# The recurrence of a Mamba-style layer with routed experts: each engine's step reordered, link by link, and z projected two sequences ahead

## The edit

The steps of all engines are reordered, and no arithmetic is changed. On VectorE, `choose` and `positions`, which stood together ahead of `gated`, are set apart, `norm` is cut into `residual` and `statistics` and put behind `gated`, and the splitting of expert weights moves ahead of `turn`. On TensorE the scores are computed a step earlier (`scores(k+1)`), z is projected for `k+2`, and the squares' sums and output projection are done for `k` instead of `k-1`. The sums of squares move to another PSUM bank, the masked distances get a second buffer, and four extra matmuls (`hold_clock`) stand in most steps; the counts of filler matmuls in the prologue change.

```diff
@@ -113,7 +113,7 @@
         U = sb("U", [P, 4, L])
         V = sb("V", [P, 4, L])
         R = sb("R", [P, 2, 4, L])
-        D2 = sb("D2", [P, H, P])
+        D2 = sb("D2", [P, 2, H, P])
         E = sb("E", [P, H, 3, P])
         Pm = sb("Pm", [P, H, 3, P])
         yg = sb("yg", [P, 2, L])
@@ -199,7 +199,7 @@
         Sb = ps[:, 2:6, 0:3 * P]
         Yb = ps[:, 6, :].rearrange("p (c t) -> p c t", c=2)
         Mb = ps[:, 7, :]
-        ssqP = ps[:, 7, L:L + 2]
+        ssqP = ps[:, 6, 0:2]
         Hb = ps[:, 2:6, :]
         Ob = [ps[:, q, 0:2 * P].rearrange("p (s d) -> p s d", s=2) for q in (0, 6)]
         Tb = [ps[:, q, :] for q in (7, 1)]
@@ -467,12 +467,12 @@
 
             def distances(b):
                 pool.wait_ge(s_D[b % 4], 16 * (b // 4) + 16)
-                if b > 0:
-                    pool.wait_ge(s_E, 8 * b)
+                if b > 1:
+                    pool.wait_ge(s_E, 8 * (b - 1))
                 gp.affine_select(out=Db[b % 4][:, :, 0, :], in_=Db[b % 4][:, :, 0, :], compare_op=ALU.is_ge,
                                  fill=-FAR, base=0, pattern=[[0, H], [1, P]],
                                  channel_multiplier=-1).then_inc(s_Dm, 1)
-                gp.affine_select(out=D2[:, :, :], in_=Db[b % 4][:, :, 1, :], compare_op=ALU.is_ge,
+                gp.affine_select(out=D2[:, b % 2, :, :], in_=Db[b % 4][:, :, 1, :], compare_op=ALU.is_ge,
                                  fill=-FAR, base=0, pattern=[[0, H], [1, P]],
                                  channel_multiplier=-1).then_inc(s_Dm, 1)
 
@@ -509,14 +509,16 @@
                             in_=rows[:, b % 4, c, j, :], in_offset=None).then_inc(s_xg[b % 4], 16)
 
             def step(k):
-                if live(k, -1):
-                    rms_rows(k - 1)
-                if live(k, 1):
-                    distances(k + 1)
+                if live(k, 2):
+                    if k < 0:
+                        pool.wait_ge(s_Em, EM)
+                    rotate(k + 2)
                 if live(k, -1):
                     ln_rows(k - 1)
+                if live(k, 0):
+                    rms_rows(k)
                 if live(k, 2):
-                    rotate(k + 2)
+                    distances(k + 2)
                 if live(k, -1):
                     low_part(k - 1)
                 if live(k, -2):
@@ -531,9 +533,9 @@
                         in_=yr[:, r % 4, s, :], in_offset=None,
                         bounds_check=2 * T - 1, oob_is_err=False).then_inc(s_yk[r % 4], 16)
 
+            distances(0)
             rotate(0)
             steps(step)
-            rms_rows(NSEQ - 2)
             ln_rows(NSEQ - 2)
             rms_rows(NSEQ - 1)
             ln_rows(NSEQ - 1)
@@ -628,7 +630,7 @@
                     act.wait_ge(s_rat, 2)
                 for h in range(H):
                     ac.activation(E[:, h, 0:2, :], Db[b % 4][:, h, :, :], ACT.Exp, bias=pA[:, 2 * b, h:h + 1]).then_inc(s_E, 1)
-                    ac.activation(E[:, h, 2, :], D2[:, h, :], ACT.Exp, bias=pA[:, 2 * b + 1, h:h + 1]).then_inc(s_E, 1)
+                    ac.activation(E[:, h, 2, :], D2[:, b % 2, h, :], ACT.Exp, bias=pA[:, 2 * b + 1, h:h + 1]).then_inc(s_E, 1)
 
             def add_eps(b):
                 act.wait_ge(s_ssq, b + 1)
@@ -677,22 +679,23 @@
                 ac.mul(w2p[:, bass.ds(e, 1), :, 0, :].rearrange("p o c d -> p (o c) d"), raw2, WS).then_inc(s_wh, 1)
 
             def step(k):
-                if live(k, -1):
-                    squares(k - 1)
-                if live(k, 1):
-                    tanh_z(k + 1)
-                if live(k, -1):
-                    add_eps(k - 1)
                 if live(k, 1):
                     exponentials(k + 1)
                     keep_x(k + 1)
+                if live(k, 0):
+                    squares(k)
+                if live(k, 2):
+                    tanh_z(k + 2)
+                if live(k, 0):
+                    add_eps(k)
                 if live(k, -1):
                     normal_rows(k - 1)
                     copy_x1T(k - 1)
                 if live(k, -2):
                     lay_rows(k - 2)
-                if live(k, 1):
-                    split_high(k + 1)
+                if k < 0:
+                    split_high(0)
+                split_high(k + 2)
                 if k == 2:
                     bias_high()
 
@@ -736,13 +739,11 @@
                 if routed(n):
                     routed_result(n, par)
 
+            tanh_z(0)
             steps(step)
-            squares(NSEQ - 2)
-            add_eps(NSEQ - 2)
-            split_high(NE)
-            lay_rows(NSEQ - 3)
             squares(NSEQ - 1)
             add_eps(NSEQ - 1)
+            lay_rows(NSEQ - 3)
             normal_rows(NSEQ - 2)
             lay_rows(NSEQ - 2)
             copy_x1T(NSEQ - 2)
@@ -864,7 +865,7 @@
                     dve.wait_ge(s_sq, b)
                 v.tensor_tensor(yg[:, :, :], Yb, szr[:, b % 2, :, :], ALU.mult).then_inc(s_yg, 1)
 
-            def norm(b):
+            def residual(b):
                 dve.wait_ge(s_o, b + 1)
                 dve.wait_ge(s_rm, 2 * b + 2)
                 if b > 0:
@@ -872,6 +873,8 @@
                 for j in range(2):
                     v.scalar_tensor_tensor(out=x1p[:, j, :], in0=Mb[:, j * P:(j + 1) * P], scalar=rms[:, j:j + 1],
                                            in1=hid[:, 2 * b + j, 0:P], op0=ALU.mult, op1=ALU.add).then_inc(s_x1p, 1)
+
+            def statistics(b):
                 for j in range(2):
                     dve.wait_ge(s_x1p, 2 * b + j + 1)
                     v.bn_stats(st[:, j, :], x1p[:, j, :]).then_inc(s_st, 1)
@@ -972,24 +975,25 @@
                     turn(k + 2)
                 if live(k, 1):
                     gate(k + 1)
-                if live(k, -1):
-                    norm(k - 1)
-                if live(k, 2) and k >= 0:
-                    turn(k + 2)
-                if live(k, -1):
-                    shift_rows(k - 1)
-                if live(k, -2):
-                    choose(k - 2)
-                if live(k, -2):
-                    positions(k - 2)
-                if live(k, 0):
-                    gated(k)
-                if live(k, 1):
-                    diagonal(k + 1)
                 if k == 0:
                     split_low(0)
                 if live(k, 0):
                     split_low(k + 1)
+                if live(k, 2) and k >= 0:
+                    turn(k + 2)
+                if live(k, 0):
+                    gated(k)
+                if live(k, -1):
+                    residual(k - 1)
+                    statistics(k - 1)
+                if live(k, -2):
+                    choose(k - 2)
+                if live(k, -1):
+                    shift_rows(k - 1)
+                if live(k, 1):
+                    diagonal(k + 1)
+                if live(k, -2):
+                    positions(k - 2)
                 if k == 3:
                     bias_low()
 
@@ -1033,12 +1037,14 @@
             turn(0)
             steps(step)
             weigh(NSEQ - 1)
-            norm(NSEQ - 2)
+            residual(NSEQ - 2)
+            statistics(NSEQ - 2)
+            gated(NSEQ - 1)
             split_low(NE)
-            gated(NSEQ - 1)
             shift_rows(NSEQ - 2)
             choose(NSEQ - 3)
-            norm(NSEQ - 1)
+            residual(NSEQ - 1)
+            statistics(NSEQ - 1)
             positions(NSEQ - 3)
             shift_rows(NSEQ - 1)
             choose(NSEQ - 2)
@@ -1192,8 +1198,9 @@
             project_dt(2)
             keep_warm(7, 1)
             project_dt(3)
-            keep_warm(7, 8)
+            keep_warm(7, 12)
             sums()
+            keep_warm(7, 2)
             pe.wait_ge(s_nA, 3)
             te.transpose(cumT, nAt[:, :, :, :].rearrange("p b h j -> p (b h j)"), ident[:, :]).then_inc(s_cT, 1)
 
@@ -1248,6 +1255,7 @@
                 pe.wait_ge(s_xs, b + 1)
                 if b > 0:
                     pe.wait_ge(s_yg, b)
+                    pe.wait_ge(s_rm, 2 * b - 1)
                 else:
                     pe.wait_ge(s_tab, 2)
                 ring = 2 * (b % 2)
@@ -1316,14 +1324,6 @@
                 m.then_inc(s_rk, 1)
 
             def step(k):
-                if live(k, 0):
-                    scores(k)
-                if live(k, -1):
-                    project_out(k - 1)
-                if live(k, 1):
-                    project_z(k + 1)
-                if live(k, -1):
-                    sum_squares(k - 1)
                 if live(k, 2):
                     project_bc(k + 2)
                 if k < 0:
@@ -1333,13 +1333,24 @@
                 if live(k, 1):
                     project_x(k + 1)
                 if k < 0:
-                    keep_warm(6, 8)
-                if live(k, -1):
-                    turn_x1(k - 1)
+                    keep_warm(6, 4)
+                scores(k + 1)
+                if live(k, 2):
+                    project_z(k + 2)
+                if live(k, -2):
```

(24 more changed lines are left out.)

## The program it belongs to

```python
# attention-like part, per sequence
proj = hidden @ W_in                       # z, x, B, C, dt
dt = softplus(proj[..., -4:] + dt_bias); alpha = exp(-dt * exp(A_log))
Bm, Cm = rope(Bm, cumsum(dt)), rope(Cm, cumsum(dt))
h = alpha * h + beta * outer(Bprev, xprev) + gamma * outer(B_t, x_t)    # scan over tokens
y = (C_t . h) * silu(z)
y = y / sqrt(mean(y * y) + 1e-6) * norm_weight
x = layernorm(hidden + y @ W_out)
# experts
routing = softmax(x @ router_w + router_b); best two, weights normalised
out = layernorm(x + shared(x) + sum_of_two(weight * expert(x)))          # gelu experts, 128 -> 512 -> 128
```

## Where the time went without the edit

| | before |
|---|---|
| median time | 308.73 us |
| profiled execution: its own time, its span | 308.57 us, 306.8 us |
| TensorE busy | 235.0 us (77%) |
| VectorE busy | 226.7 us (74%) |
| ScalarE busy | 166.9 us (54%) |
| GpSimd busy | 156.1 us (51%) |
| mean granted TensorE clock | 0.856 |

### Profiler output for the unedited kernel

The page is one execution under the profiler, slowest core; times in us unless marked ns, Lnnn a source line. Parts: engine busy times, 40 slices in busy tenths (PEclk is TensorE's granted clock), DMA queues, the critical chain, the costliest instruction groups (busy, mean ns, idle before and its releaser), DMA issues.

```text
span 306.8 us, 6724 instructions
## 1 busy us (share of the span) xinstructions
PE 235.0 (77%) x2093; PEld 192.8 (63%) x2093; DVE 226.7 (74%) x589; ACT 166.9 (54%) x421; POOL 156.1 (51%) x196
## 2 busy tenths in 40 slices
PE   8897684884884949749599693999999999999200
PEld 4786364572763728547476472988888888898100
DVE  1246879799867998677767679777886777778780
ACT  2458653448445180542824852467676667774463
POOL 8132707346454755547374672025666566664571
PEclk9979998798597885968759677899999999999955
DMA  7745998621020300203010111112222222102622
GB/s 227 325 124 198 333 412 306 215 69 70 18 88 0 105 0 30 76 1 106 1 35 2 44 53 45 40 47 68 81 65 65 72 81 80 54 20 47 229 61 78
DMA packets 22037, 30.45 MB, mean 99 GB/s; under 512 B 2960, under 2 KB 16983, under 8 KB 22004
## 3 DMA queue, kind: packets, MB, share of 16 engines
q1 hardware_dynamic: 18800, 25.04, 24.7%
q0 software_dynamic: 2496, 4.27, 4.2%
q10 hardware_dynamic: 708, 0.72, 0.8%
HBM read 15.88 MB, written 15.04 MB: 101 GB/s over the span
## 4 chain that ended last, share of the span: by engine, by line
PE 38%; DVE 12%; POOL 6%; issue 5%; ACT 3%; DMA 1%; SPq 0%; ACTq 0%; DVEq 0%; POOLq 0%
PE ps L1407 6%; POOL routed_rows L507 5%; PE ps L1406 5%; PE ps L1408 4%; PE ps L1350 4%; PE ps L1351 4%; PE ps L1352 4%; PE ps L1367 2%; PE ps L1401 2%; DVE hidT L1116 2%; ACT hidT L778 1%; PE ps L1346 1%; PE ps L1275 1%; DVE fst L1119 1%; DVE q L904 1%
## 5 line engine op out<-in xcount | busy, mean ns | idle before, releaser
L529 POOL DMA_INDIRECT routed_results<-cum,idall x46 | 47.8, 1039 | 45.9 <-ACT cum L729 37.9
L1407 PE MATMUL ps<-w2p,U 128*128 (+1 forms) x248 | 49.4, 225 | 0.0
L1406 PE MATMUL ps<-w2p,V 128*128 (+1 forms) x248 | 49.0, 225 | 0.0
L1408 PE MATMUL ps<-w2p,U 128*128 (+1 forms) x248 | 48.8, 223 | 0.0
L507 POOL DMA_INDIRECT routed_rows<-rows,posu x32 | 34.6, 1082 | 24.5 <-DVE posu L941 16.1
L1012 DVE TENSOR_TENSOR V<-dt,U 128x512 f16<-128x512 f32 x62 | 42.9, 693 | 2.1
L1010 DVE CAST U<-dt 128x512 f16<-128x512 f32 x62 | 28.5, 459 | 18.5 <-PE ps L1408 18.5
L721 ACT ACTIVATE dt<-ps,bcur 128x256 f32<-128x256 f32 x92 | 36.2, 484 | 0.2 <-PE ps L1352 0.2
L1407 PEld LDWEIGHTS ps<-w2p,U 128*128 128x128 f16 x248 | 24.7, 100 | 2.5 <-issue 0.2
L1350 PE MATMUL ps<-xh,sc 128*128 128x256 f16 x92 | 25.5, 277 | 0.2 <-ACT dt L721 0.2
L1351 PE MATMUL ps<-xl,sc 128*128 128x256 f16 x92 | 25.5, 277 | 0.0
(11 more groups left out here) (221 smaller groups left out, 654.0 us busy)
## 6 DMA issues: line engine op xcount, KB each, us to landing
routed_rows<-filler SPq DMA_DIRECT2D x13, 660.0 KB, 11.2
cum<-routed_rows SPq DMA_DIRECT2D x23, 132.0 KB
w1r<-in_w SPq DMA_DIRECT2D x9, 256.0 KB, 3.0
w2r<-in_w SPq DMA_DIRECT2D x9, 256.0 KB, 3.6
cum<-cum_rows SPq DMA_DIRECT2D x4, 512.0 KB, 5.4
dt<-cum_rows SPq DMA_DIRECT2D x4, 512.0 KB, 6.4
hid<-in_hidden SPq DMA_DIRECT2D x4, 256.0 KB, 5.5
cosT<-routed_results SPq DMA_DIRECT2D x2, 512.0 KB, 4.4
```

The costliest lines, as they stand in the source:

```text
L529: gp.indirect_dma_start(out=yk, out_offset=bass.IndirectOffsetOnAxis(ap=idall[:, r, s:s + 1], axis=0), in_=yr[:, r % 4, s, :], in_offset=None,
L1406: te.matmul(to, gl[:, par, c0:c0 + P], w2e[:, f, 0, :], start=False, stop=False)
L1407: te.matmul(to, gh[:, par, c0:c0 + P], w2e[:, f, 1, :], start=False, stop=False)
L1408: m = te.matmul(to, gh[:, par, c0:c0 + P], w2e[:, f, 0, :], start=False, stop=(f == FC - 1))
```

## A guess before measuring

VectorE was taken to bound the kernel where the change acts. Waits of 9.4 us and contention of 9.2 us made 18.6 us; less 2 to 3 us for TensorE's tight list, about 16 us remained: 292.5 us, range 285 to 302.

## Measured

Faster: a run takes 2.9% less time than it did.

The changed kernel takes 299.36 us (298.29 to 300.85), against 308.44 us for the kernel before on the same chip: a ratio of 0.9711, 95% interval 0.9665 to 0.9758. It is faster by 9 us; 16 us were forecast.

What follows compares the result with a forecast made beforehand.

Steps and rivals of the forecast that it cites:

- VectorE bounds the recurrence: Where the change acts, VectorE's list of a step is nearly full and loses only short waits on its list's neighbours.
- `choose` comes out from under GpSimd's `rotate`: On VectorE, two small `choose` operations slowed under `rotate` (0.98 and 1.19 us) should return to 0.17 us each.
- The term for it, 9.2 us: Gain from `choose` no longer running beside GpSimd's `rotate`: 1.83 us of a step, over five steps 9.2 us.
- The two waits: VectorE, 50 to 150 us: `positions` for TensorE's ranks (5.3 us), `gate` for the tanh (4.1 us); both go, 9.4 us.
- a late `project_out`: End of TensorE's list: waits for turned x1, delaying next B and C projection and `turn` some tenths; within 2 to 3 us.
- The extra matmuls as a cost: TensorE: four more matmuls a step, 1.87 us where they stood before; 2 to 3 us taken off for its tight list.
- The feared way to end slower: TensorE's in-order list bounds, VectorE's waits move to `turn` and `weigh`, extra matmuls cost 9.4 us: 318 us; slower 0.09.

## Afterwards

### Why the prediction was right in direction and too large in size

In what follows a step runs from one `weigh`, the weighing of the scores on VectorE, to the next. There are seven such steps between the eight sequences; the third to the sixth are called full, because both `rotate` and `choose` run in them.

**VectorE bounds the recurrence: right in the main.** It waited for 17.0 of 115.4 us before and for 16.2 of 109.9 us after, and worked the rest. What its waits gave, though, was settled by TensorE and by a transfer, as shown below.

**`choose` comes out from under GpSimd's `rotate`: right, and this is the main cause of the gain.** While `rotate` runs, small operations of `choose` with two operands in SBUF took 0.98 and 1.19 us instead of 0.17. In the new order three larger operations, with one operand in PSUM or only one in all, stand between. `choose` fell from 23.5 to 16.4 us over the recurrence, 7.1 us. With `residual` and `statistics` put back ahead of `turn`, so that `choose` begins earlier against `rotate`, it grew again from 3.28 to 4.20 us a step, and one of its operations took 1.19 us. The Trainium skill, page "SBUF — State Buffer", section "Who interferes with whom", says that a VectorE instruction with two inputs in SBUF contends with a GpSimd instruction that reads SBUF, and that one with at most one SBUF input does not, outside the 2-port modes; the trace agrees: under the first `rotate` operation, which ran from 72.42 to 73.68 us in the profile before, the single-input reduction of 128x16 stayed at 0.17 us, and the two-input operation behind it took 0.98.

```profile
72.53 0.17 DVE L899 TENSOR_REDUCE rr<-lg 128x2 f32<-128x16 f32 x1
```

**The term for it, 9.2 us, was mis-sized, because the contention was only looked for where it stood.** It assumed 1.83 us in each of five steps; four have both `choose` and `rotate`, which gives 7.3, and 7.1 were measured. But GpSimd's masking of distances (`distances`) and its `low_part`, which ran beside other work before, now run beside the diagonal: 3.35 us instead of 2.2 in the four full steps, 4.7 us more. The diagonal of the second step, which `rotate` no longer meets, gave back 1.8 (4.18 to 2.18 us), so that it is 3.0 us more over the recurrence. With `distances` put ahead of `rotate` the diagonal was back at 2.18 us in all full steps, and `low_part` then met the cast behind it; the kernel took 298.49 us, within the spread of the changed kernel. The term is thus worth 7.1 - 3.0 = 4.1 us.

**The two waits, of `positions` for TensorE's ranks (5.3 us) and of `gate` for the tanh of z (4.1 us), should go, 9.4 us in all: they went, and the step from there to a gain failed.** VectorE waits 17.0 us in the recurrence before and 16.2 us after, so 0.8 us was gained. Two new waits took the place of the old ones.

- The splitting of expert weights now stands ahead of `turn`. In the second step it waited 4.78 us for weights queued behind filler writes. With those weights loaded ahead of the fillers the step fell from 16.60 to 13.36 us and the kernel took 296.94 us, a gain over the changed kernel that its spread does not set apart. No term of the sum stood for this wait.
- `turn` waits 7.4 us in the four full steps for the projection of B and C; before it waited 0.3 us in them. Some tenths a step had been allowed for a late `project_out`, within 2 to 3 us that were to cover the extra matmuls too.

The projection writes the scores' PSUM banks, so it can start only when `weigh` ends, 1.75 us after its start. In us from the start of `weigh`, the four full steps read:

| full step, before / after | first | second | third | fourth |
|---|---|---|---|---|
| projection begins | 1.90 / 3.91 | 3.48 / 2.47 | 1.91 / 1.90 | 3.39 / 2.20 |
| projection takes | 1.97 / 2.34 | 1.98 / 2.82 | 1.97 / 3.75 | 1.98 / 2.53 |
| projection ends | 3.87 / 6.25 | 5.46 / 5.29 | 3.88 / 5.65 | 5.37 / 4.73 |
| VectorE is ready for `turn` | 4.04 / 4.04 | 6.04 / 3.55 | 3.60 / 3.55 | 5.94 / 3.56 |

In the second and fourth the projection ended as late before; VectorE had been held until then by the wait of `gate` for the tanh (1.75 and 1.66 us) and one of 0.64 us behind it:

```profile
86.63 1.98 PE L1243 MATMUL ps<-hidT,win 128*128 128x256 f32 x8
...
86.65 0.69 DVE L837 SCALAR_TENSOR_TENSOR szr<-th,ps 128x512 f32<-128x512 f32 x1 [1.75 <-ACT th L614]
```

With that wait gone, `turn` waits there for the projection, 1.78 and 1.22 us: the old wait had hidden another of almost its size. In the first and third the projection itself ends later. In the first it begins 2.0 us later, because TensorE is still at `route` and `project_out`:

```profile
65.78 2.05 PE L1283 MATMUL ps<-wout,yg 128*128 128x128 f32 x8
67.63 2.34 PE L1250 MATMUL ps<-hidT,win 128*128 128x256 f32 x8
```

In the third it begins at once and takes longer. Over the four steps of the changed kernel, starting later than `weigh` allows makes up about 2.9 us of the 7.4, and matmuls slower than 1.97 us about 3.6. So a late `project_out` was of the size allowed, and the slower matmuls and the hidden wait were not thought of.

Two single causes are ruled out. With `positions` ahead of the diagonal, TensorE's `route` no longer waited for it and the projection began as soon as `weigh` ended in three steps, yet `turn` waited 8.6 us and the kernel took 305.05 us, as its matmuls took 3.66 to 3.75 us there. And without the four extra matmuls and the wait ahead of them, `turn` still waited 8.3 us. What VectorE does between `weigh` and `turn` can hide part of the wait: that gap holds 1.9 us of work, `gate` and the splitting, about as much as before, when `residual` and `statistics` stood there and the splitting ahead of `weigh`. With `residual` and `statistics`, 1.2 us, put there as well, the waits fell from 2.25, 1.78, 2.14 and 1.22 us to 0.96, 0.69, 1.01 and 0.00. In three of the four steps the longer `choose` used this up, and the kernel took 303.66 us, with its first `weigh` 2.6 us later and 2.0 us of waiting for weights in the other step.

The slower matmuls go with TensorE's clock. In the profile before, the projection of the third full step:

```profile
105.64 1.97 PE L1243 MATMUL ps<-hidT,win 128*128 128x256 f32 x8 [0.73 <-DVE Pm L856]
```

with the granted clock of its stretch:

```profile
105.60:107.60 2.00, 1.97 (x10) 1.55 (x12) 1.70 (x7) 0.35 (x1) 1.80 (x4) 1.00 0.06 17
```

and in the profile after, that of the same step:

```profile
101.21 3.75 PE L1250 MATMUL ps<-hidT,win 128*128 128x256 f32 x8 [0.69 <-DVE Pm L857]
```

with the granted clock of its stretch, and what TensorE did before, `route` behind a wait:

```profile
101.20:105.00 3.80, 3.79 (x10) 2.61 (x12) 1.66 (x3) 2.83 (x8) 2.54 (x3) 0.50 0.38 99
```

```profile
97.62 0.99 PE L1311 MATMUL ps<-vecs,x1Tb 128*128 128x8 f32 x4 [2.11 <-DVE pq L939]
```

The columns of the stretches are from:to, length, busy us and counts of PE, PEld, DVE, ACT and POOL, then granted clock, DMA share and GB/s. The eight matmuls shown took 1.97 us at a granted clock of 1.00 (2.4 GHz), behind other work of TensorE; after, where TensorE waits and does small work just before, they took 3.75 us at 0.50 (1.2 GHz). The Trainium skill, page "TensorE: Matmul & The Clock Gate", section "What's actually happening", says that the gate follows how busy the engine has lately been; the trace agrees, with 0.50 where TensorE had waited 2.11 and 0.69 us around small work, and 1.00 where it had waited 0.73.

**The extra matmuls as a cost: over-priced.** They took 1.03 us a step and not 1.87, and taking them out, with the wait ahead of them, gained nothing (301.50 us). The feared way to end slower, TensorE's list as the bound with the waits moved to `turn`, came true only in part: waits did move to `turn`, but not through these matmuls.

**The prologue was left out of the sum, so what it gave was not forecast.** The first `weigh` came 3.77 us earlier in the profile. In the profile before, TensorE's clock was 0.57 in the stretch of the table matmuls (17 to 21 us), and 1.00 in the one after. With the prologue's old order and counts put back the kernel took 301.35 us, within the spread, and the first `turn` came 1.05 us later at an unbroken clock. How much of the 3.77 us the prologue's change secures, and how much is a clock that differs between executions, stays open. Nor does it reach the end whole. In all six profiles with the new order of the steps and the weights of the second step behind the filler writes, ScalarE could start on these weights only at 53.1 to 55.8 us, though the first `weigh` lay anywhere between 35.0 and 38.0. A lead from the prologue is thus in part waited away in the second step: with the old prologue the first `weigh` was 2.7 us later than in the changed kernel and the third only 0.9.

The sum as measured: 3.8 us in the prologue, 7.1 from `choose`, -3.0 from the diagonal, 0.8 from the waits, 0.6 from the rest of the recurrence and -0.3 behind it, 9.0 us. The first term and the waits belong together: by the third `weigh`, 2.2 us of lead are left, and 7.05 us come from there to the last, with the shorter `choose` as the main cause.

### What to carry to other kernels

Before a named wait is counted as a gain, look for what the next operation would wait for without it: a wait can hide another one of almost its size, as the wait for the tanh did here in two steps. When the order of work is changed, go through all pairs that will newly run side by side on VectorE and GpSimd, not only the pair that the change separates. Where a short group of matmuls stands on the path, see what TensorE does just before it: making that engine wait less elsewhere can leave it idle there, and here the group then ran at half the clock. And time won ahead of a transfer that lands no earlier is waited away.

### What was not expected of the hardware

Affine selects of GpSimd, with a single input, stretch two-operand operations of VectorE as `rotate` does: of the eight of 128x128 in the diagonal, the one under each select took 0.72 and 0.71 us, against 0.34 or less without; together with one of 0.75 us under `low_part` this makes 3.35 us of 2.18. And the prologue's clock differs between executions of kernels with the same prologue: the stretch of 32 to 36 us had 1.00 in three profiles, with the first `weigh` at 35.0 to 35.3 us, and 0.57 to 0.64 in three others, with the first `weigh` at 36.6 to 37.9.
